# Graph attention with edge gates: another order of silu, tanh and the gates' matmuls in each iteration, and the index list loaded ahead of the other tables

### Which function is being tuned?

```python
def gat_conv(h, src, dst, W, al, ar, residual):          # called twice
    feat = (h @ W).reshape(N, H, D)
    el = jnp.sum(feat * al, axis=-1)
    er = jnp.sum(feat * ar, axis=-1)
    e = jax.nn.leaky_relu(el[src] + er[dst], NEG_SLOPE)
    emax = jax.ops.segment_max(e, dst, num_segments=N)
    ex = jnp.exp(e - emax[dst])
    denom = jax.ops.segment_sum(ex, dst, num_segments=N)
    a = ex / denom[dst]
    msg = feat[src] * a[:, :, None]
    rst = jax.ops.segment_sum(msg, dst, num_segments=N)
    ...
# second block, per edge: rbf is 64 wide, W1 64x256, W2 256x256
gate = jax.nn.sigmoid(jax.nn.silu(rbf @ W1 + b1) @ W2 + b2)
msg = gate * h[src]
aggr = jax.ops.segment_sum(msg, dst, num_segments=h.shape[0])
upd = jax.nn.silu(jnp.concatenate([h, aggr], axis=-1) @ U1 + c1) @ U2 + c2
```

### What was edited?

In an iteration, silu moves from behind the rows of visit 6 to behind the next iteration's exponentials. The gates' second matmuls move from behind sums 8 and 10 to behind sums 13 and 15, tanh from behind the rows of visits 10 and 11 to behind those of visits 2 and 3 of the next iteration, where it writes the other buffer of `gate` (with one pair behind the loop). The transposes and first matmuls move from behind sums 0 and 3 to behind sums 4 and 8, the copy from behind add 1 to behind add 5. The load of the index list is issued as soon as the gathers of its buffer are through, ahead of the waits of the other tables.

```diff
--- before.py
+++ after.py
@@ -1098,9 +1098,11 @@
 
         @block.sync
         def _(sp):
+            def sources(i, p):
+                sp.dma_start(index[:, p, :], M.src_col[:, bass.ds(i * U, U)]).then_inc(index_up[p], 16)
+
             def tables(i, p):
                 v = i * U
-                sp.dma_start(index[:, p, :], M.src_col[:, bass.ds(v, U)]).then_inc(index_up[p], 16)
                 row = M.local_row[bass.ds(v * P, U * P)].rearrange("(o n) -> o n", o=1)
                 sp.dma_start(local_b[:, p, :], row.broadcast_to([P, U * P])).then_inc(tables_up[p], 16)
                 sp.dma_start(local_c[:, p, :], M.local_col[:, bass.ds(v, U)]).then_inc(tables_up[p], 16)
@@ -1117,8 +1119,10 @@
 
             sp.dma_start(tile_r, M.tile.rearrange("(o n) -> o n", o=1)).then_inc(tiles_up, 16)
             sp.dma_start(block_r, M.block.rearrange("(o n) -> o n", o=1)).then_inc(tiles_up, 16)
-            tables(0, 0)
-            tables(1, 1)
+            for p in range(2):
+                sources(p, p)
+            for p in range(2):
+                tables(p, p)
             V1_d, b1_d, V2_d, b2_d = gates
             blocks = [sp.alloc_register(f"sp{layer}_block{v}") for v in range(QUAD)]
             for n in range(2):
@@ -1153,6 +1157,7 @@
                 i = j * 2 + p
 
                 sp.wait_ge(gathered[p], j * (16 * U) + 16 * U)
+                sources(i + 2, p)
                 sp.wait_ge(shrunk_up, i + 1)
                 sp.wait_ge(hot_up, 4 * i + 4)
                 tables(i + 2, p)
@@ -1182,7 +1187,7 @@
                 sp.dma_start(M.gates[layer - 1][(NI + p) * P:(NI + p + 1) * P, :], gate[:, p, :, :].rearrange("p v f -> p (v f)"))\
                     .then_inc(gate_stored[p], 16)
                 sp.wait_ge(rbf_up[p], (NI // 2 + 1) * 16 * QUAD)
-                sp.wait_ge(gate_stored[p], (NI // 2 + 2) * 16)
+                sp.wait_ge(gate_stored[p], (NI // 2 + 2 + p) * 16)
                 sp.wait_ge(tables_up[p], (NI // 2 + 1) * 16 * TABLES)
                 sp.wait_ge(index_up[p], (NI // 2 + 1) * 16)
 
@@ -1277,6 +1282,8 @@
             pe.wait_ge(tiles_up, 32)
             pe.wait_ge(ready, 1)
             pe.wait_ge(gate_weights_up, 80)
+            for c in range(2):
+                pe.matmul(psH[:, c, :], ones_wide[:, :], b2_wide[:, 0:1].broadcast_to([P, 512]), start=True, stop=True).then_inc(gate_in, 1)
             for _ in prepare(0, 0, 0):
                 pass
 
@@ -1288,14 +1295,14 @@
                     pe.wait_ge(hot_up, 4 * i + 4)
                     for u in range(U):
                         sums(i, p, u)
-                        if u == 0:
+                        if u == 4:
                             gate_turn(i, p, j)
-                        if u == 3:
+                        if u == 8:
                             gate_first(i)
-                        if u in (8, 10):
-                            gate_second(i, (u - 8) // 2)
                         if u in after:
                             next(steps, None)
+                        if u in (13, 15):
+                            gate_second(i, (u - 13) // 2)
                     for _ in steps:
                         pass
 
@@ -1315,16 +1322,16 @@
                     ins.then_inc(gate_hidden_up, 1)
 
             def tanh(i, p, j, c):
+
                 if c == 0:
-                    act.wait_ge(gate_stored[p], j * 16 + 16)
+                    act.wait_ge(gate_stored[1 - p], j * 16 + 16)
                 act.wait_ge(gate_in, 2 * i + c + 1)
-                act.activation(gate[:, p, 2 * c:2 * c + 2, :].rearrange("p v f -> p (v f)"), psH[:, c, :], ACT.Tanh, scale=0.5)\
+                act.activation(gate[:, 1 - p, 2 * c:2 * c + 2, :].rearrange("p v f -> p (v f)"), psH[:, c, :], ACT.Tanh, scale=0.5)\
                     .then_inc(gates_up, 1)
 
             act.wait_ge(gate_weights_up, 80)
-            act.sem_inc(gates_up, 2)
             for p in range(2):
-                act.sem_inc(gate_stored[p], 16)
+                act.sem_inc(gate_stored[p], 16 * p + 16)
             weights(0, 0)
             with act.Fori(0, NI // 2) as j:
                 for p in range(2):
@@ -1335,12 +1342,13 @@
                             row = G[:, p, u, h * HW:h * HW + D]
                             ins = act.activation(row, row, ACT.Copy, scale=G[:, p, u, h * HW + D:h * HW + HW])
                         ins.then_inc(weighed, 1)
-                        if u == 6:
-                            silus(i)
-                        if u >= OWN - 2:
-                            tanh(i, p, j, u - (OWN - 2))
+                        if u in (2, 3):
+                            tanh(i, p, j, u - 2)
                         if u == OWN - 1:
                             weights(i + 1, 1 - p)
+                            silus(i)
+            for c in range(2):
+                tanh(NI, 0, NI // 2, c)
 
         @block.vector
         def _(dve):
@@ -1476,7 +1484,7 @@
                     dve.load(regs, tile_r[0:1, bass.ds(i * U, U)])
                     for u in range(U):
                         add(i, p, u)
-                        if u == 1:
+                        if u == 5:
                             gate_copy(i)
                         if u in weigh_after:
                             weigh(i, p, weigh_after[u])
```

### Where does the old version spend its time?

The page is one execution under the profiler, slowest core; times in us unless marked ns, Lnnn a source line. Parts: engine busy times, 40 slices in busy tenths (PEclk is TensorE's granted clock), DMA queues, the critical chain, the costliest instruction groups (busy, mean ns, idle before and its releaser), DMA issues. The chain is left out here.

```text
span 8245.6 us, 163743 instructions
## 1 busy us (share of the span) xinstructions
PE 6258.0 (76%) x31396; PEld 4445.5 (54%) x31397; DVE 5844.3 (71%) x16890; ACT 4573.5 (55%) x14214; POOL 5376.0 (65%) x5301
## 2 busy tenths in 40 slices
PE   0578888888888758888888888506888888888879
PEld 0445555555555545555555555305666666666668
DVE  4577777777777767777777777786666666666633
ACT  0467777777777547777777787652222222222222
POOL 1277777777777467777777777517777777777721
PEclk9888888888888879889898888758999999999989
DMA  3555655555655545555555555565555555555533
GB/s 63 160 154 174 177 173 172 172 170 173 175 170 159 153 141 154 153 152 155 155 153 154 152 158 150 162 192 157 161 155 161 156 158 156 162 157 158 157 116 108
DMA packets 814276, 1285.12 MB, mean 156 GB/s; under 512 B 458724, under 2 KB 548632, under 8 KB 812634
## 3 DMA queue, kind: packets, MB, share of 16 engines
q0 software_dynamic: 266736, 753.44, 33.4%
q1 hardware_dynamic: 547402, 531.03, 20.0%
q10 hardware_dynamic: 80, 0.02, 0.0%
HBM read 1088.41 MB, written 248.31 MB: 162 GB/s over the span
## 5 line engine op out<-in xcount | busy, mean ns | idle before, releaser
L1197 POOL DMA_INDIRECT attend_G<-table,attend_index x3392 | 3486.5, 1028 | 1276.2 <-issue 838.2
L1246 PE MATMUL attend_psP<-attend_G,attend_hot 128*128 128x260 f32 x6656 | 2334.0, 458 | 219.8 <-DVE attend_hot L1355 111.9
L1336 ACT ACTIVATE attend_G<-attend_G 128x64 f32<-128x64 f32 x9984 | 2447.9, 339 | 6.8
L1742 POOL DMA_INDIRECT messages_G<-h,messages_index x1696 | 1735.0, 1023 | 572.4 <-issue 438.4
L1246 PEld LDWEIGHTS attend_psP<-attend_G,attend_hot 128*128 128x128 f32 x6656 | 1230.3, 214 | 742.9 <-DVE all_acc L1449 305.1
L1449 DVE TENSOR_TENSOR all_acc<-all_acc,attend_psP 128x260 f32 x3120 | 1307.0, 419 | 249.6 <-PE attend_psP L1246 133.6
L1796 PE MATMUL messages_psP<-messages_G,messages_hot 128*128 128x256 f32 x3328 | 881.4, 394 | 97.9 <-DVE all_acc L1895 96.8
L1274 PE MATMUL attend_psH<-attend_V,attend_hidden 128*128 128x256 f32 x3328 | 865.5, 390 | 0.0
L1833 ACT ACTIVATE messages_gate<-messages_psG 128x512 f32<-128x512 f32 x416 | 248.4, 597 | 1090.3 <-PE messages_psG L1788 1090.3
L1788 PE MATMUL messages_psG<-messages_W,messages_hidden 128*128 128x256 f32 x3328 | 846.1, 384 | 0.0
L1895 DVE TENSOR_TENSOR all_acc<-all_acc,messages_psP 128x256 f32 x1664 | 694.8, 418 | 205.7 <-DVE messages_G L1877 85.7
(11 more groups left out here) (254 smaller groups left out, 8107.2 us busy)
## 6 DMA issues: line engine op xcount, KB each, us to landing
attend_local_b<-local_row SPq DMA_DIRECT2D x212, 512.0 KB
gates<-attend_gate SPq DMA_DIRECT2D x212, 512.0 KB
messages_early<-gates SPq DMA_DIRECT2D x212, 512.0 KB
attend_G<-table,attend_index POOLq DMA_INDIRECT x3392
attr<-in_edge_attr_dram SPq DMA_DIRECT2D x96, 512.0 KB, 6.1
attend_rbf<-attr SPq DMA_DIRECT2D x848, 32.0 KB
messages_G<-h,messages_index POOLq DMA_INDIRECT x1696
messages_rbf<-attr SPq DMA_DIRECT2D x848, 32.0 KB
```

The lines of the kernel that those rows point to most:

```text
L1197: pool.indirect_dma_start(G[:, p, u, :], None, M.table, bass.IndirectOffsetOnAxis(index[:, p, u:u + 1], 0))\
L1246: pe.matmul(psP[:, u % BANKS, 0:ROW], hot[:, p, u, :], G[:, p, u, :], start=True, stop=True).then_inc(summed, 1)
L1336: ins = act.activation(row, row, ACT.Copy, scale=G[:, p, u, h * HW + D:h * HW + HW])
L1742: pool.indirect_dma_start(G[:, p, u, :], None, M.h3, bass.IndirectOffsetOnAxis(index[:, p, u:u + 1], 0))\
```

### What were the times without the change?

| | us |
|---|---|
| median of 3 runs | 8252.82 (8249.03 to 8266.10) |
| the profiled execution, its own time | 8247.37 |
| its span | 8245.6 |
| PE (TensorE matmul) busy | 6258.0 (76%) |
| DVE (VectorE) busy | 5844.3 (71%) |
| POOL (GpSimd) busy | 5376.0 (65%) |
| ACT (ScalarE) busy | 4573.5 (55%) |
| PEld (TensorE weight load) busy | 4445.5 (54%) |
| ACT busy, stretch 200 to 2650 us (first attention layer) | 1784.31 of 2450 |
| ACT busy, stretch 2950 to 5350 us (second attention layer) | 1818.83 of 2400 |
| 1500 to 2500 us: POOL busy with the gathers of L1197, and its idle before them | 715.5 and 284.6, of which 179.0 issue and 34.5 the index list |
| 1500 to 2500 us: TensorE's wait for `rbfT` ahead of the first matmuls (L1261) | 117.3 |
| one sum, two matmuls of L1246 without a wait between them | 0.70 |

### Faster or slower?

Slower: a run takes 13.5% more time than it did.

The changed kernel takes 9,369.07 us (median of 4, 9,366.89 to 9,377.30) against 8,250.92 for the kernel before: 1.1353 times as long, 95% interval 1.1334 to 1.1373, or 1,118 us more. The profiled execution took 9,377.3 us. Spread over 208 iterations that is 5.4 us for each.

What follows compares the result with a forecast made beforehand. The prediction took a loop through TensorE, VectorE and ACT as the bound: 12.0 us, then 12.0 and 0.4, is 24.4 us an iteration, 1.7 more; times 208 iterations, 350 us slower. It forecast 8,600 us, range 8,370 to 8,850.

Steps and rivals of the forecast that it cites:

- the loop, and that it is longer than the waits it removes: TensorE behind sum 13 waits for silu, behind exp, diff and the transposes; closes at 24.4 us an iteration, 1.7 more than now.
- the chain from the transposes to silu: Transposes to end of exp 2.2 us, table load 1.28, four silus 1.57: 5.0 us, with two sums of 0.7 on TensorE.
- ACT's wait for the second matmuls: On ACT, 4.2 us an iteration before the change, which was to take most of it away.
- the stretch from the transposes to the end of sum 0: Silu chain 5.0 us, second matmuls 2.1, sums 1.4, keep matmul and turn 0.7, second matmuls 2.1, sum 0 0.7: 12.0 us.
- the first group of second matmuls: On TensorE, directly behind the wait for silu: put at 2.1 us.
- the other stretch, from there to the next transposes: VectorE's adds, one-hots and scans: 13.5 us less 1.5 of idle, 12.0, plus 0.4 for issue and semaphores.
- the 1.7 us of loss that was forecast: Per iteration, 24.4 us against 22.7; times 208 iterations, 350 us slower.
- The rival of the prediction: VectorE and TensorE overlap more, ACT's waits the true limit: iteration 21.5 us, time 8,000 us; faster by over 0.2% given 0.13.
- the early index list: Loading the index list earlier in the iteration takes away at most 0.8 us of waiting.

### Why the prediction had the direction right and the size wrong

**What the measured outcome came from.** The change moves silu behind the next iteration's exponentials and the gates' second matmuls behind sum 13 of the same iteration. That closes a loop through three engines that has to be walked once an iteration: transposes of the maxima on TensorE, `diff` on VectorE, exp and silu on ACT, second matmuls and the last sums on TensorE, then the next iteration's adds on VectorE. TensorE, which takes its work in order, stands idle 4.2 us in it. In the mean of all iterations of the two traces, one goes from 22.2 to 27.6 us, and the kernel from 8,251 to 9,369 us. With silu alone put ahead of the exponentials, where ACT stands idle 8.3 us anyhow, the kernel took 8,825 us; with silu ahead and the gates' store one turn later, so that it does not hold up the index list, it took 8,145, 1.6% less than the kernel before. So the loop through silu is the main cause, and the late index list a second limit right behind it.

**Right: the loop, and that it is longer than the waits it removes.** The prediction read from the kernel before that the chain from the transposes to silu takes 5.0 us, and that TensorE has only two sums of 0.7 us to put there. In the changed kernel's timeline it takes 5.6 us (1524.19 to 1529.77), exp ending 2.7 us behind the transposes and not 2.2, and TensorE is idle 4.25 us of it. That ACT's wait for the second matmuls would mostly go was right too (4.2 to 1.9 us an iteration in the first layer), and it bought nothing, since ACT then waits 8.3 us for `diff`.

The table load in that chain is 1.28 us in the trace, and silu starts 0.02 us behind its end, the load 0.01 us behind exp. The Trainium skill, ScalarE: Activation LUTs, section What ACT_TABLE_LOAD costs, gives about 1283 ns for the load, which agrees, and a drain of about 1380 ns with each switch to a different set, which this chain does not show; the trace decides, and the sum needs no such term here.

**Wrong: the stretch from the transposes to the end of sum 0, put at 12.0 us.** It was summed with matmul durations taken at full clock. Measured to the next add 0 it is 13.0 us. Two terms were too small by 2.0 us together: the chain to silu by 0.6, and the first group of second matmuls, which took 3.5 us (1529.82 to 1533.28) where 2.1 were put in. The terms behind them were too large by 1.0 us: from there to add 0 it is 3.9 us where 4.9 were put in, as sums 14 and 15 and the keep matmul took 1.1 us (1533.28 to 1534.41) for 2.1. That the miss of this stretch is only 1.0 us is partly luck. The trace shows why the second matmuls took longer: the granted clock is 1.2 GHz (0.50) from 1502 to 1504 us, directly behind the idle wait, and four matmuls take 1.35 to 1.92 us that take 1.03 at 2.4 GHz. With unread matmuls put into the wait, they took 2.1 us, and the kernel 368 us less (8,955 against 9,323 us, both with the gates' store one turn later). The stretch with this fall got 1.5 us shorter in it, 318 us over 208 iterations: this fall of the clock is worth a good quarter of the 1,118 us, and the prediction left it out.

The Trainium skill, TensorE: Matmul & The Clock Gate, section HAM oscillation — how this bites in real kernels, describes waits between bursts of matmuls that send the clock back to half each time round a loop. By that rule, the trace agrees: the second matmuls behind the wait run at the lower clock in all 206 iterations of the changed kernel, and in none once the wait was filled.

**Wrong: the other stretch, from there to the next transposes, put at 12.4 us.** The prediction read 13.5 us of VectorE's work up to the last scan from one iteration of the kernel before and took 1.5 us of idle time in it as removable. In the changed kernel VectorE needed 14.1 us from add 0 to the end of that scan (1509.97 to 1524.05), and the transposes started 0.1 us later. The idle time did not go (in the mean of all iterations 2.3 us up to the last scan before, 2.4 after): VectorE waits for TensorE's small matmuls between its scans, twice 1.0 us an iteration (74.5 and 73.1 us in 73). In the timeline they stand behind sums of 1.23 us, which take 0.70 at 2.4 GHz, and behind the first matmuls, which the change put into this stretch and which take 2.08 us, as the clock is at 1.2 GHz for about 7 us of it. The iteration that the prediction read was a short one, too: its fall of the clock lasted under 4 us, and in the mean VectorE needs 14.2 us there in the kernel before, not 13.5, and 14.2 in the changed kernel too.

**The sum as it came out.** In the mean of all iterations, the stretch from add 0 to the transposes went from 15.5 to 14.4 us, though the second matmuls left it, and the other from 6.7 to 13.2. Against the terms of 12.4 and 12.0 us these are misses of 2.0 and 1.2 us. The iteration before was read as 22.7 us, where the mean is 22.2, which hides another 0.5. With the 1.7 us of loss that was forecast, these make the 5.4 us measured.

**The rival of the prediction**, that ACT's waits were the true limit and the iteration would fall to 21.5 us, fails for the change. Its number is met once the loop is opened: with silu ahead and the later store an iteration is 21.6 us in the first layer. That ACT sets the pace there is not shown; it still waits 97.1 us for `diff` and 99.5 us for the first matmuls in 46 iterations.

**Wrong: the early index list, put at a gain of 0.8 us at most.** In fact the list comes later than before. SyncE, in order as well, stands at the store of the gates until tanh is done in the next iteration, and GpSimd waits 6.5 us for the list where it waited 0.8 us an iteration in the first layer. With the store a turn later and nothing else this cost was 46 us of 9,369, because the loop hides it; with silu ahead it was 680 us (8,825 to 8,145, from 1.071 to 0.984 of the kernel before).

**What stays open.** What the fall of the clock behind add 0 costs by itself: unread matmuls at the iteration's start as well did not remove it and moved the time by 5 us. What the traces show is what goes with it. In the kernel with the wait filled and the later store, iterations whose fall lasts 6 to 8 us take 14.0 us from add 0 to the last scan, and those whose fall lasts 2 to 4 us take 13.0. In the changed kernel 184 of 205 iterations are of the long kind (14.1 us) and 9 of the short (13.0); before, 74 were of the long kind and 113 of the short. What makes one long or short is open. The runs also do not split the gain of 1.6% of the opened order between the earlier index list, tanh in the next iteration and the moved matmuls.

### What carries over to other kernels?

Before moving a stage across the turn of a software pipeline, write down the loop of releases that it closes, engine by engine, in the order each engine takes its work: a wait that vanishes on one engine is worth nothing if another engine now stands in order behind a longer chain. A stage belongs where its engine waits anyhow, here silu in front of exp and not behind it. Where TensorE gets a new wait like this one of 4.2 us, sum the matmuls behind it with rows at 1.2 GHz too (here 3.5 us for 2.1), and look at what else stands in order behind the moved result, on the DMA-issuing engine too.

### What did the runs show of the hardware?

- 14 matmuls of 512 columns that nobody reads, put into TensorE's wait, made the kernel 241 us faster (9,369 to 9,128), and 368 us faster where no transpose waited for a gather in 1500 to 2500 us (9,323 to 8,955).
- The clock can stay down while TensorE is busy: in the changed kernel it is at 1.2 GHz from about 1516 to 1522 us, through slices in which TensorE is busy 1.99 to 2.00 of 2 us. Ahead of them stand a slice in which it was busy 0.82 (1512 to 1514) and one in which it was busy throughout (1514 to 1516).
- With one order of instructions, this fall has two lengths: in the kernel with the wait filled and the store later, 2 to 4 us in 75 iterations and 6 to 8 us in 126, and the work around it takes 13.0 and 14.0 us.
- A limit taken away can show another just behind it to which the first profile hardly points: the wait of TensorE for gathers was 1.5 us in 2,000 in the changed kernel's second layer, and 3.7 us in every iteration there once silu was moved.
